# Three masked attentions: the two products of ones between the projections and the attend product are left out

## What was changed

The three calls of the masked attention pass `dense=0` in place of `dense=2`, so that the loop in `fill` has no turns. The wait at the top of `fill` stays.

```diff
-                        context=context, key_mask=key_mask, dense=2)
+                        context=context, key_mask=key_mask, dense=0)
...
-                        context=context, score_mask=d["mask_1x1xSxS2_ff0"].rearrange("a b q k -> (a b q) k"), dense=2)
+                        context=context, score_mask=d["mask_1x1xSxS2_ff0"].rearrange("a b q k -> (a b q) k"), dense=0)
...
-                        ln_scale=w("L3_ffn", "ln1_scale"), ln_shift=w("L3_ffn", "ln1_shift"), dense=2)
+                        ln_scale=w("L3_ffn", "ln1_scale"), ln_shift=w("L3_ffn", "ln1_shift"), dense=0)
```

## The computation

```
q = _split_heads(query_input @ Wq.T + bq)          # 16 heads of 8
k = _split_heads(key_input @ Wk.T + bk)
v = _split_heads(value_input @ Wv.T + bv)
scores = einsum('bhqd,bhkd->bhqk', q, k) / sqrt(8)
scores = where(mask == 0, -1e+30, scores)
attn = softmax(scores, axis=-1)
ctx = einsum('bhqk,bhkd->bhqd', attn, v)
return ctx.transpose(0, 2, 1, 3).reshape(B, -1, D) @ Wo.T + bo
```

## The kernel as it stood

| | |
|---|---|
| time, median of 3 (lowest to highest) | 4150.5 us (4147.1 to 4159.6) |
| profiled execution: its own time / its span | 4152.8 / 4151.0 us |
| PE busy in the span | 3065.7 us, 74% |
| DVE, ACT, POOL busy | 64%, 51%, 46% |
| granted TensorE clock, mean of the span | 0.85 |
| products of ones | 128 in each of l0x, l3x, l3a |
| first and last of them, l0x | 57.5 and 401.7 us |
| the same, l3x | 2801.8 and 3146.0 us |
| the same, l3a | 3244.5 and 3591.4 us |

### Profiler output for the unedited kernel

The page is one execution under the profiler, slowest core; times in us unless marked ns, Lnnn a source line. Parts: engine busy times, 40 slices in busy tenths (PEclk is TensorE's granted clock), DMA queues, the critical chain, the costliest instruction groups (busy, mean ns, idle before and its releaser), DMA issues. The chain is left out here.

```text
span 4151.0 us, 86882 instructions
## 1 busy us (share of the span) xinstructions
PE 3065.7 (74%) x31028; PEld 2405.3 (58%) x31028; DVE 2642.1 (64%) x7412; ACT 2099.3 (51%) x4483; POOL 1922.7 (46%) x1821
## 2 busy tenths in 40 slices
PE   5999159999934349999996109949994799733994
PEld 3787036666623238888885006737783577632553
DVE  4777766666568448888885201237777677665555
ACT  3676035555469538888883004417662566411331
POOL 3665111111134237777772474526663566476442
PEclk9999579999956569999996559979996899855997
DMA  3000023333299953333331112240000000011225
GB/s 76 14 13 7 2 81 130 130 128 128 108 159 164 154 114 99 98 104 100 98 94 47 33 51 69 72 115 13 15 12 1 4 2 2 34 46 47 65 66 157
DMA packets 276210, 295.81 MB, mean 71 GB/s; under 512 B 40918, under 2 KB 227162, under 8 KB 275290
## 3 DMA queue, kind: packets, MB, share of 16 engines
q1 hardware_dynamic: 250842, 251.81, 24.7%
q0 software_dynamic: 16640, 34.37, 2.4%
q10 hardware_dynamic: 8320, 4.19, 0.3%
HBM read 133.14 MB, written 157.16 MB: 70 GB/s over the span
## 5 line engine op out<-in xcount | busy, mean ns | idle before, releaser
L1312 POOL TENSOR_TENSOR l1x_rstd<-l1x_var_eps,minus_half 128x1 f32<-128x1 f32 x64 | 37.0, 579 | 506.0 <-DVE l1x_var_eps L1512 505.9
L2938 POOL DMA_INDIRECT regions_out<-l3e_answers,l3e_answer_row x136 | 135.7, 998 | 156.0 <-DVE l3e_answers L3070 152.5
L402 POOL TENSOR_TENSOR l3a_probs<-l3a_probs,l3a_negmax 128x1024 f32<-128x1024 f32 x64 | 121.7, 1902 | 137.4 <-DVE l3a_negmax L620 137.4
L402 POOL TENSOR_TENSOR l0x_probs<-l0x_probs,l0x_negmax 128x1024 f32<-128x1024 f32 x64 | 121.8, 1903 | 134.7 <-DVE l0x_negmax L620 134.7
L402 POOL TENSOR_TENSOR l3x_probs<-l3x_probs,l3x_negmax 128x1024 f32<-128x1024 f32 x64 | 121.8, 1902 | 134.7 <-DVE l3x_negmax L620 134.7
L2539 POOL DMA_INDIRECT rows_out<-l2f_answers,l2f_answer_row x128 | 122.8, 960 | 130.5 <-DVE l2f_answers L2637 82.8
L2983 PE MATMUL l3e_psum<-l3e_w_in,l3e_rows_T 128*128 x272 | 154.7, 651 | 19.6 <-issue 15.1
L3022 ACT ACTIVATE l3e_rows_T<-l3e_psum,l3e_ln_shift,l3e_ln_scale 128x128 f32<-128x128 f32 x136 | 62.2, 458 | 205.1 <-PE l3e_psum L2976 205.1
L1475 ACT COPY l1x_next_values<-l1x_psum 128x512 f32<-128x512 f32 x128 | 75.0, 586 | 166.1 <-PE l1x_psum L1386 166.1
L2571 PE MATMUL l2f_psum<-ident,l2f_rows 128*128 128x128 f32 x128 | 19.7, 278 | 186.5 <-DMA l2f_rows<-rows_in 186.5
L2533 POOL DMA_INDIRECT rows_in<-l2f_send,l2f_row_to x128 | 123.1, 962 | 73.5 <-issue 73.5
(11 more groups left out here) (506 smaller groups left out, 11153.1 us busy)
## 6 DMA issues: line engine op xcount, KB each, us to landing
regions_in<-zeros SPq DMA_DIRECT2D x1, 33800.0 KB, 257.9
next_keys<-l1x_next_keys SPq DMA_DIRECT2D x64, 512.0 KB, 2.6
next_values<-l1x_next_values SPq DMA_DIRECT2D x64, 512.0 KB, 2.8
l2x_keys_T<-next_keys SPq DMA_DIRECT2D x64, 512.0 KB, 4.1
l2x_values<-next_values SPq DMA_DIRECT2D x64, 512.0 KB, 3.6
l3e_rows<-regions_in SPq DMA_DIRECT2D x136, 65.0 KB
rows_in<-zeros SPq DMA_DIRECT2D x1, 8320.0 KB, 60.2
l2f_rows<-rows_in SPq DMA_DIRECT2D x32, 260.0 KB, 2.7
```

The costliest lines, as they stand in the source:

```text
L402: nc.gpsimd.tensor_tensor(probs[:, s, :].rearrange("p (h k) -> p h k", k=SEQ), probs[:, s, :].rearrange("p (h k) -> p h k", k=SEQ), bcast( ...
L2938: pool.indirect_dma_start(rows_out[:, :], bass.IndirectOffsetOnAxis(answer_row[:, b, :], 0), answers[:, b, :], None).then_inc(answers_sent ...
```

## Expected

Two wait loops, TensorE's nearly gapless order and one spanning two periods, were taken to set the 5.50 us period; 0.115 us over 192 tiles took 22 us off 4150.5 us, giving 4128 us, stated as 4130 us, range 4105 to 4235 us.

## Timing with the edit

The kernel now needs 0.69% more time.

| | before | without the products |
|---|---|---|
| time, median (lowest to highest) | 4150.5 us (4146.1 to 4159.6) | 4182.2 us (4169.4 to 4185.1) |
| ratio, with 95% interval | 1 | 1.0069 (1.0053 to 1.0084) |
| span of the profiled execution | 4151.0 us | 4181.6 us |
| granted clock, mean of the span | 0.85 | 0.84 |

A forecast was written before the change was run, and what follows sets the result against it.

The forecast's parts named there:

- The period would fall from 5.50 us by 0.115 us: Tile loop of the masked attention: attend starting 0.23 us earlier was to shorten each 5.50 us period by 0.115 us.
- 22 us of gain: Over the 192 tiles of the masked attention, the shorter period was to save 22 us of 4150.5 us.
- Gaps of half a microsecond should not take the clock down: TensorE in the masked attention: idle gaps of half a microsecond were to leave its clock at 2.4 GHz.
- Where a phase starts slow, the rise may come later: Start of the second masked attention: without the products the clock, at 0.50 over 2800 to 2805 us, might rise later; unsized.
- The way to the other side: Masked attention steps: clock falling to 1.2 GHz, one tile in eight adding 120 us, ending near 4250 us; slower had chance 0.30.
- slower: Whole kernel: the outcome of a time more than 0.3% longer than before, given chance 0.30.

## Afterwards

### Why the prediction was wrong

The prediction was 4130 us, 20 us faster; the kernel without the products took 4182.2 us against 4150.5 us, a ratio of 1.0069. The main cause: the two products of ones, although nothing reads them, kept TensorE's clock at 2.4 GHz. Without them it falls to 1.2 GHz for about 3.4 us, six times in 300 us of the first masked attention, and each fall in the steady part costs 1.0 to 1.5 us, about 17 us in all; a later rise of the clock at the start of the second masked attention and slower drains at the ends of the phases make up most of the rest. With one of the two products left the time was unchanged (ratio 1.0001), with both cut from 512 to 64 columns it was 0.39% slower, with none 0.69% and, measured again, 0.80%. With both products only around the first four and the last four tiles of each phase it was 0.38% slower, so about half of the loss lies in the steady parts.

Point by point:

- **The period would fall from 5.50 us by 0.115 us, since attend would start 0.23 us earlier.** Wrong; this is the first step that failed. The forecast took ScalarE's copy of the turned probabilities, which ends at 204.11 us, for the last thing that the attend product waits for, because the profile named it in the row of the weight load, and let attend follow it by 0.05 us. But attend also waits for the next copy on ScalarE, that of the attended tile before it. In the trace before it runs from 204.01 for 0.27 us, to 204.28 us, and the weight load starts 0.11 us later. In the trace after it ends at 206.61 us and the weight load starts at 206.73 us, 0.29 us behind the copy of the turned probabilities, as against 0.28 us before. So the products had held nothing back: they lay inside this wait. Once they are gone the profile names the right wait: TensorE waited for that copy 57 times, 26.2 us in all, in the first masked attention, against 4 times and 2.7 us before. The period stayed at 5.50 us between falls, with no product and with one, and 22 us of gain became none. The wait can't be left away: attend writes into the PSUM bank that ScalarE is then reading. The Trainium skill, PSUM — Partial Sum Buffer, in its section on bank collisions, says that TensorE writing a bank while another engine reads it in the same group of 32 partitions raises an error; no run here tried it.
- **Gaps of half a microsecond should not take the clock down, as it had stood at 1.00 over 4 us of an idle TensorE.** Wrong; this is the step that set the sign. That row was cut short: from 1267 to 1277 us of the same trace, still in the feed-forward, the granted clock was 0.50, with TensorE busy 7.40 of 10 us. And it said nothing on how little work keeps the clock up in a loop. After the change the clock fell with no gap longer than 0.58 us ahead of it and with TensorE busy 280.7 of 300 us. The Trainium skill, TensorE: Matmul & The Clock Gate, Part 1, says that the throttled clock is the default and that activity releases it, and its table has two states, 1.2 and 2.4 GHz. The rows agree as to the two rates: windows of 1 us stand at 0.50 or 1.00, except for those in which the clock changes (0.87 and 0.93 around the fall at 209.5 us).
- **Where a phase starts slow, the rise may come later.** Right: in the second masked attention it came 21 us behind the first mask addition, against 11 us. Its first four distances between mask additions sum to 24.8 us in place of 21.2 us. Measured again without products, the rise came 14.0 us behind and the sum was 22.2 us, so the size varies; with products at the starts it was 10.4 us behind.
- **The way to the other side: the thinner work lets the clock fall in part of the steps.** The mechanism was right; "slower" had been given 0.30. Its price was too high, and at about 4250 us lay outside the stated range of 4105 to 4235 us: one tile in eight at a full extra period of about 5 us, 120 us, where there were falls in 15 of 192 steps in the steady part at 1.0 to 1.5 us each, 17 us. A fall does not double a step: it lasts about 3.4 us of a step of 5.50 us, and TensorE has 0.38 us of idle time ahead of attend that can take up a part of it.

What the forecast could have seen in the profile before: the unmasked attention of layer 1 holds its clock without products, but there products of 512 columns stand right ahead of attend and right behind it (at 718.61, 719.62 and 721.53 us in the trace before); here behind attend come only the output and the scores. That layer 1 keeps its clock for this reason was not tested. The place of the products of ones was: moved behind the output, the same two products gave 4301.4 us against 4136.8 us, with 17 falls in 300 us. Left in place, with the period stretched to 5.87 us by an extra operation on VectorE, they held the clock at 1.00 in all three phases, and the time was just the longer period, 4201.1 us against 4131.4 us.

Left open: why the clock falls at this attend and not at that one (in the first masked attention the falls are 34, 34, 62, 34 and 62 us apart), why the products cut to 64 columns did a part of the work (11 falls in the steady parts of the three phases against 15 and 16 without products), whether their place counts by the closed slot or by what stands behind it, and why the clock of the kernel before fell at the start of the third masked attention, for 10.2 us, with the products in place.

### What to carry to other kernels

A product that nobody reads can pay for itself: before one is taken out, look whether it lies in a slot that ends in another wait anyway (then it is free), and do not take a granted clock of 1.00 in that stretch as a sign that it would stay there without it. If one is put in, try it in an idle slot right ahead of the stretch behind which the clock falls, and at full width: here place and width counted for more than presence, though products an eighth as wide still saved about half of the loss. And where an engine waits for several semaphores, look up the end of each of them: the named releaser of a wait under which other work lay can be the wrong one.

### What the runs showed of the hardware

- The granted clock fell in loops in which TensorE never idled for more than 0.6 us at a time. In the first masked attention without products all six falls between 100 and 400 us came 0.9 to 1.1 us behind the end of attend, whose 16 small products take hardly longer than their weight loads (1.95 and 1.86 us); in the third the three steady falls came between 0.3 us ahead of attend's end and 0.1 us behind it. With the products behind the output all 17 in the first came 0.0 to 0.9 us behind it.
- The share of time that TensorE is busy did not tell the two cases apart: 277.5 of 300 us with no fall in the run with the longer period, 280.7 of 300 us with six in the changed kernel.
- At half clock eight transposes took 1.92 us in place of 1.04 us, and a fall in the loop of 5.50 us cost 1.0 us (about 1.5 us in the third masked attention).
- The products did not hold the clock everywhere: in the kernel before it fell for 10.2 us at the start of the third masked attention, and with one product for 10.2 us near the end of the first.
